# Transformer layer on eight cores: routed expert rows in 16 units of 256 and 16 of 128 by token, with part of the output projection moved into the last attention pair

## The chip, the cores and the metric

The kernel runs on the eight NeuronCores of one Trainium2 chip, one program on all of them, in one launch. The metric is the device time in microseconds of the slowest core. Cores 0 to 3 are on one die, cores 4 to 7 on the other.

## What is computed

One layer on x of 4 x 4096 x 1024: attention with 16 heads of 64, then a mixture of experts, each added to its input and followed by a layer norm. Each core owns 2048 query rows of one batch and has all 4096 rows of that batch as keys.

```python
Q, K = rmsnorm(x @ Wq), rmsnorm(x @ Wk);  V = x @ Wv        # 16 heads of 64
out = softmax(Q K^T / 8) V * sigmoid(gate) ;  out = out @ Wo
x = layernorm(x + out)
scores = sigmoid(x @ gate_w.T);  top 2 of 16 experts, weights normalised, times 2.5
x = layernorm(x + sum_e route_e * (silu(x w_gate_e) * (x w_up_e)) w_down_e
                + (silu(x ws_gate) * (x ws_up)) ws_down)
```

## The kernel before, in words

All five engines run their own instruction list, made from common lists of steps (ATT, LN1, FFN), and meet at semaphores. An engine does its steps in the order of the list.

**Attention (ATT).** Eight pairs of heads, for each 4 blocks of 512 queries by 32 tiles of 128 keys, so 1024 iterations n. One iteration is a score step "s" (L438, L441: two matmuls of 64 rows each), one exponential of 128x1024 on ScalarE (L560) into a ring of eight slots, and the "pv" matmuls (L464, L466), which are issued for four tiles at once on even n. On odd n come the pieces of the next pair's projections (L490, L528), at a price of 0.22 us each by the list's own estimate. The last pair (n from 896) has no next pair, so no pieces. At the end of a block VectorE evacuates the sums ("oev", L658), makes the reciprocal of the denominators ("epi1", "inv") and writes the gated result to OgT ("epi2", L686 to L693).

**Output projection and first layer norm (LN1).** For each of 16 tiles of 128 rows: "wo", 16 matmuls from OgT and Wo_s (L796) into two halves; "p1" adds them to xacc on VectorE (L837); "st" statistics (L841); two one-column activations Ln and Exp on ScalarE (L824, L826); "xb" writes the normalised bf16 tile x2b (L849); "xt" transposes it (L806) and "xe" copies it to x2T (L854); "sc" and "se" make the 16 expert scores (L814, L860). POOL normalises the fp32 tile xacc (L867). Two halves of psP are handed out to these steps in the order of the list.

**FFN.** NSH = 8 shared units of 256 rows, then NB = 31 routed units of 256 rows (a unit belongs to one expert; 31 is the most that rounding up each expert to 256 rows can need). "gu" is 64 matmuls of 128x256 (L1061) for gate and up, followed by Silu (L1101) and a product on VectorE (L1121); "xg" transposes two tiles of gathered rows (L1073); "dn" is 16 matmuls of 128x512 (L1085). The order on TensorE is gu k, xg k+1, dn k-1. For shared units VectorE adds the result to xacc (L1140), for routed ones ScalarE copies it to eo (L1109). The routing (routing_dve, L898 to L992, 40 operations on 128x256 and smaller) stands after the first shared unit: top 2, positions within each expert by two matmuls with triangular ones, destination rows, expert of each unit. Then POOL scatters the 16 tiles of x2b twice into xslot in DRAM (L1017, 32 indirect DMAs), which SP had filled with zeros. POOL fetches the three weights of each routed unit by an indirect DMA (L1158, L1161, L1164) into a ring of three slots, waiting until the unit that used the slot is done. SP loads the rows of each unit from xslot (L1174) and stores eo to eoslot (L1179). At the end POOL gathers, for each tile, the two expert results of each token (L1187, L1190), VectorE adds them (L1198, L1201), and ScalarE and VectorE do the last layer norm (L1223 to L1233).

## Time and profile before

| what | us |
|---|---|
| median of 3 runs | 1961.9 (1957.13 to 2015.62) |
| profiled execution, its time | 1940.15 |
| profiled execution, span of the slowest core (1) | 1938.6 |
| spans of cores 0 to 3 | 1924.4, 1938.6, 1932.4, 1937.6 |
| spans of cores 4 to 7 | 1889.5, 1898.0, 1887.1, 1898.3 |
| busy on core 1: TensorE, ScalarE, VectorE, POOL | 1671.7, 1271.0, 715.7, 312.4 |

The span runs from the first to the last instruction of a core. Busy time is the union of an engine's instructions, an average over stages that have different limits. The profile is one execution, so a sum made from its rows is a sum against 1940.15, not against the median. All stretches below are of core 1 unless the group names another, in us from the span's start.

### The profile page before, as it was taken

The page shows a single profiled execution, that of the slowest core. Times are in us where ns is not written, and L with a number is a line of the kernel's source. Part 1 is how long each engine was busy: PE and PEld are TensorE (multiplying, and loading weights), DVE is VectorE, ACT ScalarE, POOL GpSimd, SP SyncE. Part 2 cuts the span into 40 slices and gives each one's busy share as a digit, 9 for nine tenths or more (in the row PEclk, how much of TensorE's full clock was granted, in tenths as well). Part 3 has the DMA queues.
Part 4 walks back from the last instruction along what each step waited for, and adds up shares of the span by engine and source line. Part 5 has one row for each costly group of instructions (what it writes and reads, how often), then busy time and mean ns, then how long its engine had stood idle before and what let it go on. Part 6 is the DMA issues. An engine that isn't in the chain of part 4 may idle for free.

```text
span 1938.6 us, 38353 instructions; the slowest of 8 cores (1887.1 to 1938.6 us)
## 1 busy us (share of the span) xinstructions
PE 1671.7 (86%) x13348; PEld 848.0 (44%) x13348; DVE 715.7 (37%) x1176; ACT 1271.0 (66%) x1341; POOL 312.4 (16%) x268
## 2 busy tenths in 40 slices
PE   4799999999999999999999877785399989989850
PEld 2333434434434434434434433344177666766630
DVE  3433343443443433444434321684033211221127
ACT  0199999999999999999999999101001222222238
POOL 2010100100100100100000230574401222212135
PEclk9899999999999999999999999997699999999885
DMA  9999296195294293393000540301705999999958
GB/s 157 259 155 156 45 109 74 19 109 66 28 109 57 38 108 48 45 109 39 2 1 2 119 110 1 66 1 70 254 3 188 318 322 312 341 335 311 301 178 283
DMA packets 108246, 254.39 MB, mean 131 GB/s; under 512 B 8980, under 2 KB 59924, under 8 KB 95140
## 3 DMA queue, kind: packets, MB, share of 16 engines
q0 software_dynamic: 67984, 185.19, 48.3%
q1 hardware_dynamic: 40084, 66.76, 10.7%
q8 instruction: 120, 1.97, 0.4%
q14 instruction: 58, 0.48, 0.1%
HBM read 273.51 MB, written 99.61 MB: 192 GB/s over the span
## 4 chain that ended last, share of the span: by engine, by line
PE 73%; ACT 7%; DMA 7%; issue 6%; DVE 6%; DVEq 0%; SPq 0%; another core or an unknown queue 0%; ACTq 0%; POOL 0%; POOLq 0%
PE psS L438 12%; PE psS L1061 11%; PE psOb L464 10%; PE psOa L464 10%; PE psP L490 9%; PE psP L528 6%; DMA xg<-xslot 5%; ACT Pring L560 4%; PE psOa L1085 3%; PE psOb L1085 3%; PE psP L796 3%; PE psP L1073 1%; PE psP L513 1%; PE psP L503 1%; DVE Ob_sb L659 1%
## 5 line engine op out<-in xcount | busy, mean ns | idle before, releaser
L560 ACT ACTIVATE Pring<-psS,ecol 128x1024 bf16<-128x1024 f32 x1024 | 1085.8, 1122 | 38.9 <-PE psS L441 35.7
L438 PE MATMUL psS<-Q_sb,K_sb 64*128 64x512 bf16 x1024 | 389.6, 381 | 32.4 <-ACT Pring L560 32.2
L441 PE MATMUL psS<-Q_sb,K_sb 64*128 64x512 bf16 x1024 | 390.7, 383 | 0.0
L464 PE MATMUL psOa<-Pring,Vp 64*128 64x512 bf16 x1024 | 261.8, 376 | 12.6 <-DVE Ob_sb L659 9.9
L466 PE MATMUL psOb<-Pring,Vp 64*128 64x512 bf16 x1024 | 262.4, 376 | 0.0
L466 PE MATMUL psOa<-Pring,Vp 64*128 64x512 bf16 x1024 | 262.1, 376 | 0.0
L464 PE MATMUL psOb<-Pring,Vp 64*128 64x512 bf16 x1024 | 261.9, 376 | 0.1
L490 PE MATMUL psP<-xT,W_p 128*128 128x512 bf16 x768 | 227.5, 387 | 6.6 <-DVE Gq_sb L686 3.5
L438 PEld LDWEIGHTS psS<-Q_sb,K_sb 64*128 64x128 bf16 x1024 | 95.2, 93 | 255.6 <-issue 187.9
L1101 ACT ACTIVATE sil<-psS 128x1024 bf16<-128x1024 f32 x39 | 39.9, 1024 | 244.4 <-PE psS L1061 167.9
L1121 DVE TENSOR_TENSOR hbuf<-psS,sil 128x1024 bf16<-128x1024 f32 x39 | 47.8, 1225 | 367.3 <-PE psS L1061 363.3
L528 PE MATMUL psP<-W_p,xT 128*128 128x128 bf16 x2048 | 153.8, 220 | 7.0 <-DVE Gq_sb L686 4.0
L528 PEld LDWEIGHTS psP<-W_p,xT 128*128 128x128 bf16 x2048 | 119.6, 98 | 81.8 <-issue 74.1
L1109 ACT ACTIVATE eo<-psOa 128x512 bf16<-128x512 f32 x62 | 37.0, 597 | 170.1 <-PE psOa L1085 170.1
L464 PEld LDWEIGHTS psOa<-Pring,Vp 64*128 64x128 bf16 x1024 | 96.1, 94 | 98.6 <-issue 21.9
L464 PEld LDWEIGHTS psOb<-Pring,Vp 64*128 64x128 bf16 x1024 | 96.4, 94 | 86.4 <-issue 1.2
L632 DVE SCALAR_TENSOR_TENSOR stats<-psP,stats 24x512 f32<-24x512 f32 x88 | 59.6, 678 | 185.2 <-PE psP L503 185.2
L490 PEld LDWEIGHTS psP<-xT,W_p 128*128 128x128 bf16 x768 | 60.7, 98 | 153.4 <-issue 116.9
L725 POOL DMA_DIRECT2D W_p<-wqkv x6 | 3.3, 553 | 756.6 <-PE psP L528 672.4
L1061 PE MATMUL psS<-xgT,wA 128*128 128x256 bf16 x992 | 113.4, 273 | 0.1
L1061 PE MATMUL psS<-xgT,wB 128*128 128x256 bf16 x992 | 113.4, 273 | 0.0
L1061 PEld LDWEIGHTS psS<-xgT,wA 128*128 128x128 bf16 x992 | 97.0, 98 | 18.2 <-issue 0.9
(169 smaller groups left out, 2118.7 us busy)
## 6 DMA issues: line engine op xcount, KB each, us to landing
wg<-w_gate POOLq DMA_DIRECT2D x16, 1024.0 KB, 55.5
wu<-w_up POOLq DMA_DIRECT2D x16, 1024.0 KB, 50.7
wd<-w_down POOLq DMA_DIRECT2D x16, 1024.0 KB, 51.7
xslot<-zz SPq DMA_DIRECT2D x62, 256.0 KB, 7.6
xg<-xslot SPq DMA_DIRECT2D x62, 256.0 KB
eoslot<-eo SPq DMA_DIRECT2D x62, 256.0 KB
xT<-xTc POOLq DMA_DIRECT2D x8, 1024.0 KB, 38.1
xacc<-xkv SPq DMA_DIRECT2D x16, 512.0 KB, 21.1
```

The source lines that it names most:

```text
L438: t.matmul(psS[:, buf * 1024:buf * 1024 + 512], K_sb[wb][0:64, kof:kof + 128], Q_sb[wb][0:64, qof:qof + 512], start=True, stop=True, tile_ ...
L441: t.matmul(psS[:, buf * 1024 + 512:buf * 1024 + 1024], K_sb[wb][64:128, kof:kof + 128], Q_sb[wb][64:128, qof:qof + 512], start=True, stop= ...
L464: t.matmul(low[:], Vp[wb][0:64, lv:lv + 128], Pring[0:64, lp:lp + 512], start=begin, stop=end, tile_position=(0, 0))
L466: t.matmul(high[:], Vp[wb][64:128, hv:hv + 128], Pring[64:128, hp:hp + 512], start=begin, stop=end, tile_position=(64, 0)).then_inc(pv_don ...
L490: mm = t.matmul(X, W_p[:, woff + d * 128:woff + (d + 1) * 128], xT[:, tcx * 4096 + d * 512:tcx * 4096 + (d + 1) * 512], start=(d == 0), st ...
L528: mm = t.matmul(X[:, q * 128:(q + 1) * 128], xT[:, tb * 4096 + d * 512 + q * 128: tb * 4096 + d * 512 + (q + 1) * 128], W_p[:, woff + d * ...
L560: s.activation(Pring[:, slot * 1024:(slot + 1) * 1024], psS[:, buf * 1024:(buf + 1) * 1024], AF.Exp, bias=ecol[:], scale=0.125).then_inc(e ...
L632: v.scalar_tensor_tensor(stats[:], X[0:24, :], 1.0 / HD, stats[:], ALU.mult, ALU.add).then_inc(psp_free[b], 1)
L796: mm = t.matmul(X, OgT[:, d * NQ + g * 128:d * NQ + (g + 1) * 128], Wo_s[:, d * D + hh * 512:d * D + (hh + 1) * 512], start=(d == 0), stop ...
L1061: mm = t.matmul(psS[:, part * 1024 + mc * BLK:part * 1024 + (mc + 1) * BLK], w[:, d * M + mc * 128:d * M + (mc + 1) * 128], rows, start=(d ...
L1085: mm = t.matmul(psE[hh][:], hbuf[k % 2][:, mc * BLK + tl * 128:mc * BLK + (tl + 1) * 128], wD[r][:, mc * D + hh * 512:mc * D + (hh + 1) * ...
L1121: v.tensor_tensor(hbuf[k % 2][:], psS[:, 1024:2048], sil[k % 2][:], ALU.mult).then_inc(h_done, 1)
```

## The change

Five things are changed together.

- **Routed units.** 16 units of 256 rows and 16 of 128. An expert gets one large unit for each 256 rows with more than 128 in the last, and a small one for a rest of up to 128. Shared units stay as they are. Tiles of 128 places: 48 for 62.
- **Rows by token.** Neither a zero fill nor a scatter of x2b. SP stores x2b by token to xrow; a table of tokens by place is made by 32 matmuls of one-hot matrices ("r5" to "r8", "rt"); POOL gathers each tile's rows from xrow and scatters eo to yrow by token and rank. Places without a token, and units without an expert, get an index beyond the bound, which the DMA leaves out. At the end SP loads plain rows of yrow. One table w16 holds all three weights of an expert, and one indirect DMA fetches them. All the indirect DMAs are POOL's: for unit b, send b-3, weights b, rows b+1.
- **Projection.** After the "epi2" of each of the first three blocks of the last pair its four tiles are cut into pieces, and up to 0.9 us of them by the list's estimate follow each odd iteration. What is left of tiles 0 to 11 comes after the last block.
- **Tiles 12 to 15** stand in the FFN list behind gu 0, dn 0 and dn 1.
- **Routing** is cut into steps r0 to r9 (and rm, rt on TensorE), spread over shared units 3 to 7. x2b has two buffers for sixteen.

```diff
 BLK = 256
-
-NB = (2 * NQ + E * (BLK - 1)) // BLK
+HALF = 128
+NBIG = (2 * NQ) // BLK
+NSMALL = E
+NB = NBIG + NSMALL
...
+def routed_units():
+
+    for i in range(NBIG):
+        yield i, (2 * i, 2 * i + 1)
+    for j in range(NSMALL):
+        yield NBIG + j, (2 * NBIG + j,)
+
+UNITS = list(routed_units())
+TILES = [(b, h, place) for b, (_, places) in enumerate(UNITS) for h, place in enumerate(places)]
+FIRST_TILE = [sum(len(p) for _, p in UNITS[:b]) for b in range(NB + 1)]
...
-                yield ("epi2", ended.pop())
+                blk = ended.pop()
+                yield ("epi2", blk)
+                if blk >= NQC * (NP - 1):
+                    g = 4 * (blk - NQC * (NP - 1))
+                    outproj += ln1_pieces(g, g + 4)
             yield from now
+            cost = 0.0
+            while outproj and cost + outproj[0][0] < 0.9:
+                c, step = outproj.pop(0)
+                cost += c
+                yield step
...
+def ln1_pieces(low, high):
+
+    for i in range(low, high + 3):
+        for hh in range(2):
+            for part in range(2):
+                if i < high:
+                    yield 0.43, ("wo", i, hh, part)
+            if hh == 0 and low <= i - 2 < high:
+                yield 0.5, ("xt", i - 2)
+                yield 0.0, ("xe", i - 2)
+            if hh == 1 and low <= i - 3:
+                yield 0.45, ("sc", i - 3)
+                yield 0.0, ("se", i - 3)
+            if hh == 1 and low <= i - 1 < high:
+                yield 0.0, ("sr", i - 1)
+            for part in range(2, 4):
+                if i < high:
+                    yield 0.43, ("wo", i, hh, part)
+            if i < high:
+                yield 0.0, ("p1", i, hh)
+        if i < high:
+            yield 0.0, ("st", i)
+        if low <= i - 1 < high:
+            yield 0.0, ("xb", i - 1)
+
+ROUTE_AT = {3: (("r0",), ("r1",)), 4: (("rm",), ("r2",), ("r3",)), 5: (("r4",), ("r5",), ("r6",)),
+            6: (("r7",), ("rt",), ("r8",)), 7: (("r9",),)}
...
+    late = [step for _, step in ln1_pieces(NT - 4, NT)]
+    mid = late.index(("wo", NT - 2, 0, 0))
+    end = late.index(("xb", NT - 1)) + 1
     for k in range(NU):
         yield ("gu", k)
         if k == 0:
-            yield ("route",)
+            yield from late[:mid]
+        if k >= 1:
+            yield from ROUTE_AT.get(k, ())[:1]
         if NSH <= k + 1 < NU:
-            yield ("xg", k + 1 - NSH, 0)
-            yield ("xg", k + 1 - NSH, 1)
+            for h in range(len(UNITS[k + 1 - NSH][1])):
+                yield ("xg", k + 1 - NSH, h)
         if k >= 1:
             yield ("dn", k - 1)
+            yield from ROUTE_AT.get(k, ())[1:]
+        if k == 1:
+            yield from late[mid:end]
+        if k == 2:
+            yield from late[end:]
...
-    xslot = nc.dram_tensor("xslot", [NB * BLK, D], BF16, kind="Internal").ap()
-    eoslot = nc.dram_tensor("eoslot", [NB * BLK, D], BF16, kind="Internal").ap()
-    wg16 = nc.dram_tensor("wg16", [E * 128, DC * M], BF16, kind="Internal").ap()
-    wu16 = nc.dram_tensor("wu16", [E * 128, DC * M], BF16, kind="Internal").ap()
-    wd16 = nc.dram_tensor("wd16", [E * 128, 4 * D], BF16, kind="Internal").ap()
+    xrow = nc.dram_tensor("xrow", [NQ, D], BF16, kind="Internal").ap()
+    yrow = nc.dram_tensor("yrow", [2 * NQ, D], BF16, kind="Internal").ap()
+    w16 = nc.dram_tensor("w16", [E * 128, 3 * DC * M], BF16, kind="Internal").ap()
...
+                    g.dma_start(out=WS[0][:, 8192:12288].rearrange("p (m j) -> p m j", m=4),
+                                in_=ws_down.rearrange("(m p) j -> p m j", p=128)).then_inc(shd_in, 16)
+                    for i in range(NT):
...
-            for zi in range(NB * BLK // 128):
-                y.dma_start(out=xslot[zi * 128:(zi + 1) * 128, :].rearrange(
-                    "p (k j) -> p k j", k=2),
-                    in_=zz[:].unsqueeze(1).broadcast_to([128, 2, 512])).then_inc(zeros_out, 16)
...
+            for i in range(NT):
+                y.wait_ge(x2b_done, i + 1)
+                y.dma_start(out=xrow[i * 128:(i + 1) * 128, :], in_=x2b[i % 2][:]
+                            ).then_inc(xrow_out[i % 2], 16)
...
+            if step[0] == "sr":
+                g = step[1]
+                s.wait_ge(mv_op, 2 * g + 2)
+                s.activation(mvc(g, 3), mvc(g, 2), AF.Ln).then_inc(rs_op, 1)
+                s.wait_ge(rs_op, 2 * g + 1)
+                s.activation(mvc(g, 4), mvc(g, 3), AF.Exp, scale=-0.5).then_inc(rs_op, 1)
...
+            elif part == "r4":
+                by_unit = rbig[:].rearrange("p (u e) -> p u e", e=E)
+                v.tensor_tensor(by_unit, pend.unsqueeze(1).broadcast_to([128, NB, E]),
+                                rcv(RC_A, NB).unsqueeze(2).broadcast_to([128, NB, E]),
+                                ALU.is_le).then_inc(tab_op, 1)
...
+                v.tensor_copy(wix[:], unit).then_inc(wix_set, 1)
+            elif part in ("r5", "r6"):
+                r = 0 if part == "r5" else 1
                 if r == 0:
...
+                v.tensor_tensor(
+                    ohp[:, r * 2048:(r + 1) * 2048].rearrange("p (g j) -> p g j", j=128),
+                    rcol[:, r * NT:(r + 1) * NT].unsqueeze(2).broadcast_to([128, NT, 128]),
+                    rcv(RC_I, 128).unsqueeze(1).broadcast_to([128, NT, 128]),
+                    ALU.is_equal).then_inc(ohp_set, 1)
+            elif part == "r7":
+                cols = vals[:].rearrange("p (g c) -> p g c", c=2 * NPLACE)
+                low, high = cols[:, :, 0:NPLACE], cols[:, :, NPLACE:2 * NPLACE]
+                v.tensor_tensor(high, qcol.unsqueeze(2).broadcast_to([128, 2 * NT, NPLACE]),
+                                rcv(RC_I, NPLACE).unsqueeze(1).broadcast_to([128, 2 * NT, NPLACE]),
+                                ALU.is_equal).then_inc(vals_set, 1)
+                v.wait_ge(vals_set, 1)
...
+                v.tensor_copy(oix[:], row).then_inc(tab_set, 1)
...
+            elif part == "rt":
+                X, b, k = bank(("tab",))
+                t.wait_ge(psp_free[b], k)
+                t.wait_ge(ohp_set, 2)
+                t.wait_ge(vals_set, 3)
...
+                mm.then_inc(psp_full[b], 1)
...
+                        psp_evacuated(t, ("xg", k - NSH, n // HALF - 1))
+                        t.wait_ge(wf_in[slot(k)], 16 * ((k - NSH) // WR + 1))
...
+        def fetch_weights(p, b, last):
+
+            unit_id, r = UNITS[b][0], (b + 1) % WR
+            if b == 0:
+                p.wait_ge(stage_out, 16 * NSTAGE)
+                p.wait_ge(wix_set, 1)
+                p.wait_ge(pv_done, 2 * NIT)
+            elif b == 1:
+                p.wait_ge(r12_set, 2)
+                p.wait_ge(tab_set, 2)
+            else:
+                p.wait_ge(dn_mm, FIRST_Q[NSH + b - 2])
+            p.indirect_dma_start(out=WS[r][:], out_offset=None, in_=w16,
+                                 in_offset=IndirectOffsetOnAxis(wix[:, unit_id:unit_id + 1], 0),
+                                 bounds_check=last[0], oob_is_err=False).then_inc(wf_in[r], 16)
+
+        def fetch_rows(p, b, last):
+
+            for q in range(FIRST_TILE[b], FIRST_TILE[b + 1]):
+                place = TILES[q][2]
+                if q == 0:
+                    p.wait_ge(tab_set, 2)
+                    for i in range(2):
+                        p.wait_ge(xrow_out[i], 16 * (NT // 2))
+                    psp_end(p, ("wo", NT - 1, 1))
+                if q >= 4:
+                    psp_end(p, ("xg",) + TILES[q - 4][0:2])
+                p.indirect_dma_start(out=xg[q % 4][:], out_offset=None, in_=xrow,
+                                     in_offset=IndirectOffsetOnAxis(gix[:, place:place + 1], 0),
+                                     bounds_check=last[1], oob_is_err=False).then_inc(xg_in[q % 4], 16)
+
+        def send_rows(p, b, last):
+
+            for q in range(FIRST_TILE[b], FIRST_TILE[b + 1]):
+                place = TILES[q][2]
+                p.wait_ge(eo_ev, 2 * q + 2)
+                p.indirect_dma_start(out=yrow,
+                                     out_offset=IndirectOffsetOnAxis(oix[:, place:place + 1], 0),
+                                     in_=eo[q % 4][:], in_offset=None, bounds_check=last[2],
+                                     oob_is_err=False).then_inc(eo_out[q % 4], 16)
 
         def ffn_pool(p):
...
+            last = [p.to_reg(n - 1) for n in (E * 128, NQ, 2 * NQ)]
+            for b in range(NB + 3):
+                if b >= 3:
+                    send_rows(p, b - 3, last)
+                if b < NB:
+                    fetch_weights(p, b, last)
                 if b == 0:
...
+                    fetch_rows(p, 0, last)
+                if b + 1 < NB:
+                    fetch_rows(p, b + 1, last)
...
+            for i in range(4):
+                y.wait_ge(eo_out[i], 16 * len(range(i, len(TILES), 4)))
+            for g in range(NT):
+                y.dma_start(out=ga[g][:], in_=yrow[g * 128:(g + 1) * 128, :]).then_inc(gab_in[g], 16)
+                y.dma_start(out=gb[g][:], in_=yrow[NQ + g * 128:NQ + (g + 1) * 128, :]
+                            ).then_inc(gab_in[g], 16)
...
```

r0 and r1 are the first 13 operations of the old routing. r2 (21 operations on up to 128x256) finds large and small units by expert, r3 (12, on up to 128x256) the place of each token, r4 (11, four of them on 128x512) the expert of each unit, r8 (8) turns the table into indices, r9 (5) the weights of the two experts.

## Rows read from the trace of the kernel before

**Rows 1.** Spans and clocks by core.
```profile
core 1: 1938.6 us, clock 0.951
...
core 4: 1889.5 us, clock 0.964
```

**Rows 2.** Windows, core 1: us, busy by engine, granted clock, DMA share, GB/s.
```profile
1090.00:1219.00 129.00, 95.73 (x764) 45.41 (x762) 26.86 (x36) 125.63 (x125) 29.75 (x14) 1.00 0.38 83
...
1460.00:1871.00 411.00, 376.10 (x2984) 274.06 (x2984) 79.21 (x99) 105.79 (x155) 81.44 (x87) 0.95 0.88 298
```

**Rows 3.** Costliest groups of the page; groups of 1219 to 1316.
```profile
L560 ACT ACTIVATE Pring<-psS,ecol 128x1024 bf16<-128x1024 f32 x1024 | 1085.8, 1122 | 38.9 <-PE psS L441 35.7
...
L824 ACT ACTIVATE mv<-mv 128x1 f32<-128x1 f32 x16 | 3.2, 203 | 85.9 <-DVE mv L846 85.9
```

**Rows 4.** Chain that ended last: start, length, what.
```profile
1244.49 3.63 PE psP L796 x16
1249.82 3.63 PE psP L796 x16
...
1303.28 3.63 PE psP L796 x16
...
1316.46 8.46 PE psS L1061 x64
```

**Rows 5.** Timeline of TensorE in pair 4, one slot.
```profile
706.83 0.39 PE L438 MATMUL psS<-Q_sb,K_sb 64*128 64x512 bf16 x1
708.23 0.82 PE L490 MATMUL psP<-xT,W_p 128*128 128x512 bf16 x3
708.99 0.39 PE L438 MATMUL psS<-Q_sb,K_sb 64*128 64x512 bf16 x1
```

**Rows 6.** Timeline of the routing: first, a 496-element, last operation.
```profile
1326.16 0.57 DVE L898 TENSOR_REDUCE rs<-rt 128x16 f32<-128x256 f32 x1
...
1340.13 0.67 DVE L967 TENSOR_TENSOR rbig<-rs,rc_s 128x496 f32<-128x496 f32 x1
...
1343.41 0.17 DVE L992 SCALAR_TENSOR_TENSOR r<-rs,rs 128x16 f32<-128x16 f32 x1
```

**Rows 7.** Timeline of core 1 in the crawl; windows of core 5.
```profile
1367.92 0.37 PE L1061 MATMUL psS<-x2T,wA 128*128 128x256 bf16 x1 [2.54 <-issue]
...
1397.29 1.02 ACT L1101 ACTIVATE sil<-psS 128x1024 bf16<-128x1024 f32 x1 [55.56 <-remote]
...
1352.00:1396.00 44.00, 42.34 (x322) 30.97 (x320) 15.17 (x20) 4.04 (x5) 26.83 (x28) 1.00 0.70 259
```

**Rows 8.** Chain: shared units, then routed units.
```profile
1416.80 7.00 PE psS L1061 x64
...
1427.81 7.00 PE psS L1061 x64
...
1485.72 6.99 PE psS L1061 x64
1497.19 6.99 PE psS L1061 x64
```

**Rows 9.** Windows of the routed stage, core 1.
```profile
1515.00:1521.00 6.00, 2.37 (x26) 1.74 (x24) 2.25 (x3) 0.00 (x0) 0.00 (x0) 0.96 1.00 367
...
1742.00:1746.00 4.00, 4.00 (x17) 1.85 (x16) 0.69 (x1) 0.60 (x1) 0.00 (x0) 0.52 0.78 326
...
1600.00:1700.00 100.00, 94.71 (x763) 69.48 (x761) 17.82 (x22) 27.30 (x40) 22.47 (x24) 0.97 0.97 325
```

**Rows 10.** Timeline of a POOL scatter; chain in the prologue.
```profile
1345.22 0.96 POOL L1017 DMA_INDIRECT xslot<-x2b,fti  x1 [0.27 <-issue]
...
49.30 1.91 PE psP L528 x32
```

**Rows 11.** Timeline of the end: last copy, first sum.
```profile
1869.12 0.60 ACT L1109 ACTIVATE eo<-psOb 128x512 bf16<-128x512 f32 x1 [0.21 <-PE psOb L1085]
...
1878.71 1.30 DVE L1198 SCALAR_TENSOR_TENSOR xacc<-ga,r,xacc 128x1024 f32<-128x1024 bf16 x1 [15.75 <-DMA gb<-eoslot,fti]
```

More of the change, by code:

```diff
@@ L99, in attention_steps @@
     yield ("s", 0)
[L100 removed]
+    pieces, chunks, mapping, sent, ended, outproj = [], 0, 0, 0, [], []
     for n in range(NIT + LAG):
@@ L535, in attention_pe @@
                         mm.then_inc(psp_full[b], 1)
+                elif kind in LN1_KINDS:
+                    ln1_pe(t, step)
                 elif kind == "gate":
@@ L651, in attention_dve @@
                         ALU.add).then_inc(psp_free[b], 1)
+                elif kind in LN1_KINDS:
+                    ln1_dve(v, step)
                 elif kind == "oev":
@@ new lines, in ln1_pe @@
+        def ln1_pe(t, step):
+            kind, g = step[0], step[1]
+            if kind == "wo":
+                _, g, hh, part = step
+                X, b, k = bank(step[:3])
+                if part == 0:
+                    t.wait_ge(wo_in, 16)
+                    t.wait_ge(psp_free[b], k)
+                    t.wait_ge(og_done, 2 * (NP * NQC - NQC + g // 4 + 1))
+                for d in (2 * part, 2 * part + 1):
+                    mm = t.matmul(X, OgT[:, d * NQ + g * 128:d * NQ + (g + 1) * 128],
+                                  Wo_s[:, d * D + hh * 512:d * D + (hh + 1) * 512],
+                                  start=(d == 0), stop=(d == DC - 1))
+                if part == 3:
+                    mm.then_inc(psp_full[b], 1)
+            elif kind == "xt":
+                _, b, k = bank(step)
+                t.wait_ge(setup_in, 48)
+                t.wait_ge(psp_free[b], k)
+                t.wait_ge(x2b_done, g + 1)
+                for d in range(DC):
+                    mm = t.transpose(PSL16[b][:, d * 128:(d + 1) * 128],
+                                     x2b[g % 2][:, d * 128:(d + 1) * 128], id_b[:])
+                mm.then_inc(psp_full[b], 1)
+            elif kind == "sc":
+                X, b, k = bank(step)
+                t.wait_ge(psp_free[b], k)
+                psp_evacuated(t, ("xt", g))
+                for d in range(DC):
+                    mm = t.matmul(X[:, 0:E], x2T[:, d * NQ + g * 128:d * NQ + (g + 1) * 128],
+                                  gwT_s[:, d * E:(d + 1) * E],
+                                  start=(d == 0), stop=(d == DC - 1))
+                mm.then_inc(psp_full[b], 1)
```

746 lines of the change are left out of this document (360 added, 386 removed).

## The prediction, made before the changed kernel was timed

> **What bounds the kernel now.** I read the spans by core first, then the busy time by stretch, then the chain that ended last, and only then single stretches of the timeline. Core 1 has the longest span, 1938.6 us, core 4 has 1889.5 [rows 1]. Core 1 has five stages. Up to 1219 it is attention. ScalarE's exponentials set the pace: 1024 of them, 38.9 us of idle time in all [rows 3]; in the last head pair, from 1090 on, ScalarE is busy 125.6 of 129 us while TensorE has only 95.7 us of work [rows 2]. From 1219.2 to 1316.5 TensorE alone is on the chain: output projection, 5.33 us per 128-row tile, of which 3.63 is matmul [rows 4]. From 1316.5 to 1461.9 it is the shared FFN of 8 units, with two holes in it: VectorE's routing runs from 1326.2 to 1343.4 with TensorE mostly waiting [rows 6], and then a crawl, in which a matmul of 0.37 us comes every 2.9 us and the next Silu waits 55.6 us. Core 5, on the other die, does 42.3 us of matmul in the same 44 us [rows 7]. Only the 32 row scatters are new in that time. From 1461.9 to 1869 come 31 routed units, and the last 69.6 us are the final layer norm.
>
> A shared unit undisturbed takes 11.0 us and a routed one 11.5 [rows 8], but 31 routed units took 407 us, 13.1 each. The chain gives the difference to transfers of xg, and in the middle of the stage the DMA engines are 97% busy at 325 GB/s [rows 9]. A unit moves 3 x 1.05 MB of weights and 4 x 0.26 MB of rows, 4.19 MB; over 13.1 us that is 320 GB/s. So the routed stage is bound by bytes, not by TensorE.
>
> **Part 1, the output projection in the last pair.** Walking the step list: tiles 0 to 7 are issued before the last exponential, 8 to 11 after it (33 of the 96 quarter pieces, too few slots being left), 12 to 15 in the FFN. Inside attention a slot is two exponentials, 2 x 1.097 = 2.19 us. With three projection matmuls in it the slot of an earlier pair took TensorE 2.16 us [rows 5]; two "wo" pieces are four matmuls, so some 2.36 us, 0.17 over the limit, in about 31 slots: 5 us. Eight "sr" steps add two activations of 0.20 us [rows 3] and a dependency each to ScalarE, partly in time that it now waits anyway: 2 us. VectorE's evacuation of a finished block can now stand behind a bn_stats: 1 us. Together **+8 us** (0 if TensorE's gaps take it, 15 if nothing overlaps).
> After attention, TensorE reaches the transpose of tile 7, which waits until VectorE has done the end of the last block and the normalisation of tile 7: seven operations of some 0.7 us, one of 1.9, one of 0.8 and their dependencies, an estimate of 9.3 us that the old order filled with tile 0; then 4 x 5.33 = 21.3, then the same tail as before, 9.5 us from the last projection to the first FFN unit [rows 4]. 40 us for 97.3: **-57 us** (-45 to -65).
>
> **Part 2, the shared FFN with four tiles and the routing in it.** Eight units at 11.0 are 88. Four tiles add 4 x 3.4 of projection, 3.4 of transposes and scores, and about 7 of waits for the layer-norm chain: 24. The 17 us hole goes, but VectorE now works ahead of the additions on which TensorE's down projection waits. Small operations take 0.17 to 0.7 us [rows 6]; by count r0 costs 2.8, r2+r3+r4 are some 16 us where VectorE has 7 free, so 9, r7 (three passes over 1536 elements, by the 0.67 us for 496) 5, r1, r5, r6 and r8 fit under a gate/up of 7 us. The two extra matmul groups on TensorE and the first row gathers add 5. Total 88 + 24 + 22 = 134 for 145.4: **-11 us**. The crawl is in the 145.4, and I count it as gone, since the burst of scatters goes. Without it (core 4's kind) this part would be a loss of 33. The bounds are 113 (no stall) and 155 (every routing operation exposed).
> Waits added: x2b has two buffers, so the normalisation of tile g waits for the store of g-2; behind it on VectorE are the evacuations that TensorE needs. A store of 0.26 MB has two tiles (10.7 us) to land: hidden; uncovered it would be 2 us per tile.
>
> **Part 3, the routed units.** Running the reference's router on its inputs, every expert of every core gets between 219 and 301 rows. So all 16 large units are full, 6 to 9 of the 16 small ones hold rows (1 to 45 each; core 1: 8), and the others' indices lie outside the table. Their DMAs move nothing. Weights are fetched 24 times instead of 31, and rows moved are 4096 in and out instead of 7936: 92 MB for 130.
> Large unit: the same 4.19 MB, at 322 GB/s 13.0 us; the first three are prefetched, 11.5. 34.5 + 13 x 13.0 = 204. Between rows, the ends are 11.5 (TensorE) and 14.6: row transfers issued by POOL go out every 0.96 + 0.27 = 1.23 us [rows 10], 213 GB/s, which makes 4.9 us of the 3.3 that a unit's 1.05 MB of rows take at 322.
> Small unit with rows: 3.2 MB, 10.0 us. TensorE needs 6.0: 64 matmuls of 128 columns at 0.06 us (32 in 1.91 [rows 10]) are 3.8, a transpose group 0.5, 8 down matmuls 1.7. 8 x 10.0 = 80. Empty unit: TensorE's 6.1, as POOL's three issues are 3.7: 8 x 6.1 = 49. Stage: 204 + 80 + 49 = 333 for 407: **-74 us**. POOL now issues five DMAs per large unit in one order: send b-3, weights b, rows b+1. 5 x 1.23 = 6.2 of 13 us, hidden. Behind its wait for eo of unit b-3 stand the weights of b, which start some 3 us later than before and for which gate/up waits as a whole. This cover is thin: each microsecond without it is half a microsecond per unit, as two fetches are in flight.
> The Trainium skill, "DMA: Bandwidth & Descriptors", section "Anatomy of one DMA — SWDGE (gpsimd) path", fits a transfer with 2.0 us plus bytes over 436 GB/s. By that a 3.15 MB fetch is estimated at 9.2 us and large units would be TensorE's. The trace shows 367 GB/s for 6 us and 325 over 100 us [rows 9], so the sum stays with 322; a stage at the faster rate is rival A.
>
> **Part 4, the end.** The results are read directly instead of through 32 indirect gathers. From the last eo copy (1869.1) to the first sum (1878.7) were 9.6 us [rows 11]; direct loads save about **4**. What follows has the same operations as before. The zero fill, gone from the first 100 us, is on no chain: 0.
>
> **Sum.** +8 -57 -11 -74 -4 = -138. 1938.6 - 138 = 1801 as a span, 1802 as a time (the profiled execution is 1940.2, 1.6 over its span). The median of the runs shown is 1961.9, 21.7 above the profiled one, though the runs are of one program. If it is a longer crawl, it goes with the crawl; if not, it stays. I take half: 1802 + 11 = 1813.
>
> **Rivals.**
> A. The transfers aren't the limit. One descriptor row of 24 KB for three of 8 KB, and one queue, reach the 367 GB/s of the best stretch [rows 9]: 11.4 us per large unit, so TensorE's 11.5, and 8.8 for a small one. 16 x 11.5 + 8 x 8.8 + 49 = 303, 30 less: **1783**. For it: the stretch exists. Against: 100 us together did not hold it.
> B. Small and empty units cost what full ones do. The chain send, fetch, gather on POOL takes each of the 16 small units 12 us: 192 for 129, +63: **1876**. For it: every DMA hangs on one in-order queue and passes two waits. Against: an empty one waits for POOL's 3.7 us only.
> C. The crawl follows row DMAs, not bursts. 32 scatters came with 45 us lost, 1.4 each [rows 7]; 96 gathers and scatters would cost 134: **1947**, no measurable change. For it: the same kind of transfer. Against: on core 5 the same 32 scatters cost TensorE nothing.
> D. TensorE at its low level. After a wait of 5.5 us its clock stood at 0.52 for 4 us [rows 9]. If the waits in each routed unit kept it there, a large unit would be 22.8 us and a small one 12: 16 x 22.8 + 16 x 12 = 557, +224: **2037**, slower. It decides from about two thirds of the routed stage at the low level. Against: the stage had such waits before and its mean was 0.95 [rows 2].
>
> **Chances.** Forecast 0.57, A 0.15, B 0.19, C 0.05, D 0.04. The range takes in A, the upper bounds of parts 2 and 3 and most of B, and leaves out C and D: 1765 to 1885. Faster by over 2% (below 1923; 2% is what a measurement can tell here) holds all but C and D: 0.91; same 0.05; slower 0.04.
>
> **What would show it.** Right: exponentials without new gaps over 0.2 us in the last pair until some 1226; the first shared gate matmul near 1268; no matmuls 2.9 us apart; the first routed gate matmul near 1402; large units 13 us apart with DMA share over 0.9, then eight at 10, then eight at 6 with an idle DMA; the last output 66 us after the last down projection. Wrong: small units all alike (B), matmuls of 0.37 us spread out while gathers run (C), a clock near 0.5 in the routed stage (D), or more than 150 us from first shared to first routed unit.

## The result, and the profile after

| | before | changed |
|---|---|---|
| median of the runs | 1988.8 us (4) | 1885.1 us (4; 1880.2 to 1887.1) |
| ratio, with 95% interval | | 0.9616 (0.9578 to 0.9655) |
| profiled execution | 1940.2 us | 1880.2 us |
| longest span in it | 1938.6 us, core 1 | 1878.7 us, core 7 |

The change makes the kernel 3.8% faster (3.5 to 4.2); 7.6% was forecast. The time, 1885.07 us, is 72 us above the forecast and just past the upper end of its range, 1885. In some executions, the profiled one of before among them, the cores of one die ran long at a lower clock; the ratios compare the other, undisturbed ones (here 1957.1 and 1961.9 us for before), and where few of these are left I list them.

By stage, against core 1 of before [rows 1, 2], from the first and last starts of the lines that bound a stage (last exponential, first gate matmul of a shared and of a routed unit, last eo copy, end):

| us | before, core 1 | forecast | after, core 1 | after, core 7 |
|---|---|---|---|---|
| attention, to the last exponential | 1216.3 | +8 | 1249.2 (+32.9) | 1243.7 |
| to the first shared gate matmul | 100.1 | -57 | 52.1 (-48.0) | 52.6 |
| shared FFN | 145.5 | -11 | 137.0 (-8.5) | 142.5 |
| routed units | 407.2 | -74 | 355.8 (-51.4) | 371.6 |
| the end | 69.5 | -4 | 67.7 (-1.8) | 68.3 |

Each step has the forecast's sign, and two miss by over 20 us. Core 1 is one of the four cores that had the crawl before. Cores 0 to 3 got 62 to 77 us shorter, but cores 4 to 7, which had no crawl, only 15 to 33 us: there the shared FFN grew from 99 us to 139 to 143. So a good part of the gain of the slowest core is the crawl that is gone. First, the attention of core 1. The waits of 1124 to 1250:

```profile
DVE xacc L880 <- PE psP L840: 39.5, 14, 6.0
...
PE psP L840 <- DVE OgT L746: 11.3, 1, 11.3
```

and its timelines of VectorE and of GpSimd (POOL):

```profile
1135.42 9.35 DVE L744 TENSOR_TENSOR OgT<-Oa_sb,Gq_sb 64x512 bf16<-64x512 f32 x1 [0.24 <-DVE Gq_sb L739]
1144.81 0.69 DVE L746 TENSOR_TENSOR OgT<-Ob_sb,Gq_sb 64x512 bf16<-64x512 f32 x1
...
1123.49 20.75 POOL L798 TENSOR_TENSOR xacc<-xacc,bob 128x1024 f32<-128x1024 f32 x9
```

TensorE's first projection piece waits 11.3 us for the gated product. Its first half takes VectorE 9.35 us, the second, of the same shape, 0.69: the first starts inside GpSimd's run of bias additions and ends 0.5 us behind that run, which ends at 1144.2. The kernel before had these additions at the same place, on core 1:

```profile
1128.02 6.96 POOL L743 TENSOR_TENSOR xacc<-xacc,bob 128x1024 f32<-128x1024 f32 x3 [0.58 <-DMA xacc<-xkv]
1132.99 2.54 DVE L691 TENSOR_TENSOR OgT<-Oa_sb,Gq_sb 64x512 bf16<-64x512 f32 x1 [0.24 <-DVE Gq_sb L686]
```

There twelve of them ran between 1100.8 and 1135.0 with pauses for transfers, the product took 2.54 us, and no projection piece waited for it. The change makes them sixteen in one run, which starts later, and puts the pieces right behind the product.

The windows of core 7, as [rows 2, 9], and then its chain through one routed unit:

```profile
1440.00:1560.00 120.00, 114.75 (x785) 79.69 (x783) 22.01 (x28) 24.91 (x36) 36.61 (x36) 0.79 0.71 270
1570.00:1660.00 90.00, 79.23 (x609) 57.56 (x607) 14.51 (x18) 21.32 (x32) 31.89 (x32) 0.92 0.75 279
```

```profile
1598.07 0.88 PE psOb L1220 x4
...
1599.03 0.61 ACT eo L1252
...
1600.41 0.35 POOL yrow L1328
...
1601.69 12.62 DMA WS<-w,wix
1614.31 0.14 issue
1614.45 9.94 PE psS L1195 x64
```

The forecast read the stage as bound by bytes, with the DMA engines over 0.9 busy. They are at 0.71 and 0.75, and 270 GB/s is not 325 [rows 9]. The chain shows why: the down projection of unit b-3 ends at 1598.9, its result is copied, GpSimd issues two scatters, and at 1601.7 the weight fetch begins, 12.6 us. Gate and up wait for the whole fetch, and then run 9.94 us, which at the full clock are 7.0 [rows 8]. In the earlier window TensorE is busy 96% of the time at a mean granted clock of 0.79. That is a stretch at 0.81 with short falls to the low level; before had only the two levels, 1.0 and 0.5 of 2.4 GHz.

The group of exponentials of core 7 shows the added waits of the attention (last figures: idle time before them), as in [rows 3]:

```profile
L610 ACT ACTIVATE Pring<-psS,ecol 128x1024 bf16<-128x1024 f32 x1024 | 1092.2, 1116 | 57.2 <-PE psS L489 53.0
```

18 us more of idle time and 6 more of busy time than on core 1 before, of the 25 by which core 7's attention ends later than its own of before (1218.6).

The mean time of one routed unit (first gate matmul to first gate matmul, mean over the 8 cores of a profile) is what the experiments are read by:

| us per unit | forecast | changed | again (r5) | e1 and e2 (r8) | e1, zero weights (r6) | r8, routing earlier (r11) |
|---|---|---|---|---|---|---|
| 16 large | 12.7 | 13.9 | 14.4 | 13.5 | 12.7 | 13.1 |
| small with rows | 10.0 | 11.2 | 11.3 | 10.7 | 10.6 | 10.6 |
| empty | 6.1 | 6.4 | 6.5 | 6.2 | 6.2 | 6.2 |

### The profile page after: what moved, and what is told of

Read it like the earlier page. It is cut to its first block, busy times and chain, and to the rows that moved or that the text cites. A ratio compares the mean times of both kernels' runs of the same rounds, so it can differ in the third digit from the quotient of the medians.

```text
span 1878.7 us, 37825 instructions; the slowest of 8 cores (1850.9 to 1878.7 us)
## 1 busy us (share of the span) xinstructions
PE 1630.2 (87%) x13220; PEld 806.6 (43%) x13220; DVE 714.1 (38%) x1198; ACT 1259.6 (67%) x1319; POOL 283.8 (15%) x239
## 4 chain that ended last, share of the span: by engine, by line
PE 74%; DVE 8%; DMA 8%; issue 6%; ACT 3%; DVEq 0%; POOL 0%; another core or an unknown queue 0%; SPq 0%; ACTq 0%; POOLq 0%
PE psS L486 13%; PE psOa L512 11%; PE psOb L512 11%; PE psS L1195 10%; PE psP L538 9%; PE psP L576 7%; DMA WS<-w,wix 6%; PE psP L840 3%; PE psOa L1220 2%; PE psOb L1220 2%; ACT Pring L610 2%; PE psP L561 1%; DVE Ob_sb L712 1%; PE psP L551 1%; DVE Oa_sb L711 1%
## 5 line engine op out<-in xcount | busy, mean ns | idle before, releaser
L486 PE MATMUL psS<-Q_sb,K_sb 64*128 64x512 bf16 x1024 | 391.4, 383 | 11.4 <-ACT Pring L610 11.2
L512 PE MATMUL psOa<-Pring,Vp 64*128 64x512 bf16 x1024 | 264.8, 379 | 12.6 <-DVE Ob_sb L712 11.1
L1195 PE MATMUL psS<-xgT,WS 128*128 128x256 bf16 (+1 forms) x2048 | 204.9, 269 | 44.8 <-DMA WS<-w,wix 38.9
L1195 PEld LDWEIGHTS psS<-xgT,WS 128*128 128x128 bf16 x2048 | 177.1, 107 | 79.9 <-issue 57.4
L1244 ACT ACTIVATE sil<-psS 128x1024 bf16<-128x1024 f32 (+1 forms) x40 | 34.1, 853 | 221.7 <-PE psS L1195 214.4
L1267 DVE TENSOR_TENSOR hbuf<-psS,sil 128x1024 bf16<-128x1024 f32 (+1 forms) x40 | 40.5, 1011 | 344.0 <-PE psS L1195 305.6
L512 PEld LDWEIGHTS psOb<-Pring,Vp 64*128 64x128 bf16 x1024 | 96.5, 94 | 89.0 <-issue 0.8
L1252 ACT ACTIVATE eo<-psOa 128x512 bf16<-128x512 f32 x48 | 28.7, 597 | 124.9 <-PE psOa L1220 121.2
L514 PEld LDWEIGHTS psOb<-Pring,Vp 64*128 64x128 bf16 x1024 | 96.8, 95 | 0.0
```

What stands on the lines that cost most here:

```text
L486: t.matmul(psS[:, buf * 1024:buf * 1024 + 512], K_sb[wb][0:64, kof:kof + 128], Q_sb[wb][0:64, qof:qof + 512], start=True, stop=True, tile_ ...
L512: t.matmul(low[:], Vp[wb][0:64, lv:lv + 128], Pring[0:64, lp:lp + 512], start=begin, stop=end, tile_position=(0, 0))
L514: t.matmul(high[:], Vp[wb][64:128, hv:hv + 128], Pring[64:128, hp:hp + 512], start=begin, stop=end, tile_position=(64, 0)).then_inc(pv_don ...
L1195: mm = t.matmul(psS[:, part * 1024 + mc * n:part * 1024 + (mc + 1) * n], W[:, at:at + 128], rows, start=(d == 0), stop=(d == DC - 1))
L1267: v.tensor_tensor(hbuf[k % 2][:, 0:4 * n], psS[:, 1024:1024 + 4 * n], sil[k % 2][:, 0:4 * n], ALU.mult).then_inc(h_done, 1)
```

## The experiments

Four groups (e1 to e4, r5 to r8, r9 to r12, r13 to r15), with before timed beside each: 1950.2, 1958.6, 1958.0 and 1944.9 us in the median of all its executions. The last group ran on another chip than the first three, so its times are compared with theirs best by the ratios to before.

**e1: weights first.** In `ffn_pool`:

```diff
             for b in range(NB + 3):
-                if b >= 3:
-                    send_rows(p, b - 3, last)
                 if b < NB:
                     fetch_weights(p, b, last)
+                if b >= 3:
+                    send_rows(p, b - 3, last)
```

> One edit in POOL's order: the weights of unit b are fetched before the results of unit b-3 are sent, not behind them. Theory (the routed stage is bound by the latency of one weight fetch, with TensorE's work of one unit beside it): the fetch now starts about 3 us after the down projection of b-3 ends and lands 12.5 us later; the edit takes 2.5 to 3 us from that chain, half of it per unit since two fetches are in flight, so 25 units x 1.4 = 35 us, and the matmuls slowed behind each wait get some of theirs back: 35 to 50 us faster than the changed kernel. Rival (bytes, or POOL's total of issues, bind): the order of the same transfers changes nothing, within 5 us.

1869.1 us, 0.9574 of before (0.9505 to 0.9643): 16 us less than the changed kernel, where 35 to 50 were expected, and the two intervals overlap, so this run alone doesn't settle it (r14 beside r11 does). Routed stages 343 to 350 us on cores 0 to 3, 359 to 368 on the others. The first nine large units took 13.6 us or more each on all eight cores, not 13.0, the later ones 13.1 in the mean, which led to the clock.

**e2: GpSimd's additions wait.** In `attention_pool`:

```diff
                     for i in range(NT):
+                        if i == 8:
+                            g.wait_ge(og_done, 2 * (NQC * (NP - 1) + 1))
                         g.wait_ge(bob_in, 16)
```

> One wait in POOL: the additions of the output bias to tiles 8 to 15 wait until the result of the first block of the last pair is written to OgT. Theory (VectorE's product with two SBUF inputs is held up by POOL's additions, 1.1 to 9.6 us for a 0.68 us operation, and the projection pieces right behind it make TensorE wait): the product takes 0.7 us on all cores, TensorE's wait of 5 to 11.5 us shrinks to about 1.5, 5 to 8 us faster. Rival (the product waits for something else, or later waits swallow the gain): the product stays long, or the time moves by less than 2 us.

Undisturbed executions 1876.6 and 1884.9. Attention ended at 1235 to 1238 us, 3 to 11 earlier (7 in the mean over the cores). VectorE's product (L744, all five of core 1; min, median and max in ns), and TensorE's wait for it:

```profile
L744 DVE TENSOR_TENSOR OgT<-Oa_sb,Gq_sb x5: 682/684/1125, 1102.4 to 1249.7; 64x512 bf16<-64x512 f32 x5
```
```profile
PE psP L842 <- DVE OgT L746: 2.7, 1, 2.7
```

The longest is 1.13 us for 9.35, the wait 2.7 for 11.3: GpSimd's additions were the cause of this wait. The kernel's time shows no clear gain by itself, as the routed stages of this profile were longer (360 to 386 us for 352 to 372).

**e3: projection after the attention.** `while outproj and ...` made `while False and outproj and ...`, so that every piece comes after the last exponential.

> No projection piece is issued inside attention; all of tiles 0 to 11 come behind its last block, in three groups of four. It isolates what moving tiles 0 to 7 in is worth. Theory (the gain was mostly spent on longer slots, waits at the block ends and the held-up product): attention ends near 1218 as before, the first shared unit starts near 1304 for 1296, so only 5 to 12 us slower than the changed kernel. Rival (the move pays what its matmul time says, 8 tiles x 5.3 us): 35 to 43 us slower.

Undisturbed 1924.9 and 1932.0. Attention ended at 1217 to 1220 us, as before, and the first gate matmul came at 1323 to 1330 for 1292 to 1301: having tiles 0 to 7 in the attention is worth some 30 us by that mark. The time is 40 to 47 us more than the changed kernel's, where 5 to 12 were expected: close to the rival's 35 to 43, with a longer routed stage on cores 4 and 5 (393 to 395 us) in it. The forecast's +8 - 57 = -49 is another comparison, with before. There the first gate matmul comes 21 us earlier in the mean over the cores (1317 to 1297), as the twelve tiles of e3 take 106 to 112 us where the sixteen of before take 98 to 102.

**e4: three fetches.** Three tables, three issues of 1.05 MB and three semaphores a unit, in the old order.

> The three weights of a unit are again three tables, three fetches and three semaphores, behind the sends as in the changed kernel; row transfers unchanged. Theory (gate/up waits for all 3.15 MB where a third would do): gate starts up to 6 us earlier than now against 2.6 us more of issues on POOL; the wait at gate disappears, a smaller one may show ahead of the down projection; 15 to 30 us faster. Rival (bytes bind, or POOL's issues bind): no change or up to 10 us slower.

One undisturbed execution, 1888.2 us: nothing gained, for 15 to 30 us expected. Large units took 13.3 us, but empty ones 9.2 in the mean and up to 11.2 on a core, with two issues more on GpSimd.

**r5: the changed kernel again.**

> The changed kernel itself, with nothing edited, as the yardstick for the other runs. Expected: 1885 us (1875 to 1895), with the attention ending at 1240 to 1249 us, about 52 us from there to the shared FFN, 137 to 143 us of shared FFN and 350 to 372 us of routed units. Theory to be tested with it: the granted clock stands at about 0.81 for some 150 us from about 1405 us in some pairs of cores (in the first profile of this kernel cores 6 and 7 alone), and the routed stage of such a core is 10 to 16 us longer than that of a core of the same run without it. Rival: the longer routed stage of cores 6 and 7 came from their own routing alone (9 small units with rows on core 7, 7 on cores 0 and 6), and cores with and without the stretch don't differ once that is taken off (5 us for each small unit with rows).

1891.1 us, 0.9664 (0.9562 to 0.9767). My expectation on the clock failed: cores 2 to 7 had the stretch at 0.81, cores 0 and 1 not, and these had routed stages of 370 and 377 us, longer than cores 2 and 3 (363, 368). While the order of the fetches sets the pace, the stretch costs little. (Core 7 fetched weights for 7 small units, not for the 9 of the expectation: its trace has 2944 packets of 24 KB, 23 fetches of 128. Core 4 has the 9.)

**r6: zeros for weights,** on e1. The host passes zeros for the six expert and shared weight arrays.

> The kernel with the weights fetched first, and zeros in place of the values of all expert and shared FFN weights: the same instructions, the same bytes, the same routing; the FFN's part of the output is left out by it. Theory (the stretch at 0.81 depends on what the TensorE array switches, so zeros don't bring it): no core shows a clock of 0.81 between 1400 and 1570 us, the first ten large units take 11.5 to 12.6 us each in place of 13.7 us, the routed stage is 15 to 25 us shorter than in the weights-first run (343 to 368 us there), and the whole some 1845 to 1855 us. Rival (the stretch follows from how busy the engine is, whatever the values): all eight cores show 0.81 from about 1405 us again, units of 13.7 us, 1865 to 1872 us. Second rival (units are bound by the weight fetch, the clock only fills the wait): no 0.81, but units at 12.6 to 14 us with PE waiting for the weights, and less than 8 us gained.

1853.5 us; no core at 0.81; routed stages 327 to 346 us. Core 7, the same windows as above:

```profile
1440.00:1560.00 120.00, 110.99 (x900) 80.53 (x897) 26.77 (x34) 29.52 (x43) 43.72 (x43) 0.99 0.86 310
1570.00:1660.00 90.00, 79.13 (x673) 57.10 (x669) 16.50 (x21) 23.98 (x37) 31.64 (x31) 0.96 0.89 318
```

In 120 us TensorE does 900 matmuls for 785, and the DMA engines move 310 GB/s. With the order and the clock out of the way the large unit takes 12.7 us, the forecast's figure, at a DMA share of 0.86 to 0.89 where over 0.9 was forecast.

**r7: ten small units,** on the changed kernel. `NRUN = NBIG + 10` in place of `NB` where units are run.

> The changed kernel with the last 6 of the 16 units of 128 rows left out (no core has rows for more than 9 of them with these inputs, so nothing of this output is lost; with other inputs it could be). It prices the empty units. Theory: each costs what its own TensorE work and its in-order waits take, 5.7 us (core 1) to 7.1 us (core 7), so the kernel gets 34 to 43 us shorter: about 1847 us. Rival B of the prediction in a weaker form (the empties stand behind the last real units' sends and would be partly hidden by them): less than 20 us, 1865 us or more.

1840.9 us, 0.9401 (0.9311 to 0.9491): 50 us less than r5 for six empty units, where their own length explains 39.

**r8: e1 and e2 together.**

> Both edits in one kernel: the weights of a unit fetched ahead of the rows sent three units back, and GpSimd's bias additions from tile 8 on held back until the block's product is through on VectorE. Theory: the two act in different stages and add up: attention ends at 1235 to 1238 us (5 to 8 us earlier than in the changed kernel), routed stage 343 to 368 us, so 12 to 20 us less than the changed kernel in the same batch, about 1867 us. Rival: what the first gains is lost again, because both only bring TensorE's dense stretch forward and with it the stretch at 0.81; then at most 8 us less.

1855.5 us, 0.9465 (0.9374 to 0.9556): 36 us less than r5, for 12 to 20 expected. Attention 1236 to 1238, routed 340 to 355 us for 363 to 383.

**r9: zeros on cores 2, 3, 5 and 7,** on e1.

> The weights-first kernel, with real expert and shared weights on cores 0, 1, 4 and 6 and zeros on 2, 3, 5 and 7 (on those four the FFN's part of the output is left out). All instructions and bytes are the same everywhere. It asks who has to be dense for the stretch at 0.81. Theory: the count of cores of a die that switch their arrays decides: two of the four in each die carry values here, so none shows 0.81. Rival: it is decided by pairs (in two profiles cores 6 and 7 alone, or all but 0 and 1, had it, always both cores of a pair and from the same time on): then cores 0 and 1 show it from about 1405 us, and 4 to 7 don't.

One execution, 1857.4 us. Cores 0, 2 and 4 from 1440 to 1560 us:

```profile
1440.00:1560.00 120.00, 119.81 (x835) 84.14 (x834) 23.23 (x31) 28.31 (x41) 43.19 (x43) 0.81 0.78 284
```
```profile
1440.00:1560.00 120.00, 106.97 (x824) 77.46 (x831) 24.34 (x31) 27.30 (x40) 39.64 (x39) 0.93 0.82 286
```
```profile
1440.00:1560.00 120.00, 109.28 (x873) 79.20 (x880) 26.21 (x34) 30.71 (x45) 44.53 (x44) 0.99 0.86 308
```

Only cores 0 and 1, both with values, had 0.81 (core 2's 0.93 are short falls to the low level after waits). The rival holds: the stretch goes by pairs, and one pair is enough.

**r10: r8 with three fetches.**

> Weights first, the additions held back, and each unit's 3.15 MB fetched by three issues of 1.05 MB with a semaphore each (gate, up, down). Theory (after weights first, the fetch queue's bytes set the pace once the clock is back at 1.0: 12.6 us for 3.15 MB and rows): splitting changes nothing of the bytes, so the large units stay at 13.7 us while the clock is 0.81 and at 12.3 to 12.8 us after it, and the time is within 6 us of 1855 us; the units of 128 rows may gain 1 us each where gate/up wait for a whole fetch. Rival (latency of the whole fetch still counts): routed stage 12 us shorter or more, 1843 us or less. Second rival (two more issues of 1.3 us a unit on GpSimd's queue hurt the small and empty units): 16 empties and small units 1 to 2 us longer each, 1865 to 1885 us.

Undisturbed 1892.5 and 1907.1, for r8's 1855.5: the second rival. Large units gain nothing (13.7 for 13.5), empties on cores 4 to 7 take 8.9 to 9.6 us for 6.4 to 6.8. GpSimd's timeline on core 4 shows one empty unit:

```profile
1770.53 1.00 POOL L1311 DMA_INDIRECT WS<-w,wix  x1 [3.59 <-PE psOb L1226]
1771.84 0.99 POOL L1311 DMA_INDIRECT WS<-w,wix  x1 [0.30 <-issue]
1773.13 0.99 POOL L1311 DMA_INDIRECT WS<-w,wix  x1 [0.30 <-issue]
1774.43 1.04 POOL L1337 DMA_INDIRECT yrow<-eo,oix  x1 [0.30 <-issue]
1775.77 1.03 POOL L1328 DMA_INDIRECT xg<-xrow,gix  x1 [0.31 <-issue]
```

Five issues, 6.3 us, and a wait for TensorE: rival B's chain, which three issues keep short.

**r11: routing earlier,** on r8. r0 and r1 at the end of step 2, and:

```diff
-ROUTE_AT = {3: (("r0",), ("r1",)), 4: (("rm",), ("r2",), ("r3",)), 5: (("r4",), ("r5",), ("r6",)),
-            6: (("r7",), ("rt",), ("r8",)), 7: (("r9",),)}
+ROUTE_AT = {3: (("rm",), ("r2",), ("r3",)), 4: (("nop",), ("r4",), ("r5",)),
+            5: (("nop",), ("r6",), ("r7",)), 6: (("rt",), ("r8",)), 7: (("r9",),)}
```

> Weights first and additions held back, and VectorE's routing pieces one shared unit earlier and all of them behind the down projection's additions rather than ahead of them (r0 and r1 with unit 2, r2 and r3 with 3, r4 and r5 with 4, r6 and r7 with 5, r8 with 6). Theory (TensorE waits for an addition that stands behind a routing piece; behind the additions VectorE has some 7 us free in each unit): the exposed part falls from about 17 us to about 7, so the shared FFN takes 127 to 132 us in place of 139 to 141, and the kernel 8 to 12 us less than 1855 us. Rival (the whole routing chain is exposed wherever it stands, because VectorE's own work is the bound): no more than 3 us.

1836.4 us, 0.9404 (0.9316 to 0.9493), 19 us less than r8 for 8 to 12 expected; shared FFN 128 to 129 us, 11 less than in r8. The routed stages got 6 us shorter too, in the mean. In the changed kernel, on core 7's VectorE, the additions of a down projection stand behind r4's last operation; in r11 behind the hidden product:

```profile
1398.64 0.18 DVE L1073 CAST wix<-rs 128x32 int32<-128x32 f32 x1
1398.81 0.69 DVE L1288 TENSOR_TENSOR xacc<-xacc,psOa 128x512 f32<-128x512 f32 x1
```
```profile
1374.90 1.22 DVE L1271 TENSOR_TENSOR hbuf<-psS,sil 128x1024 bf16<-128x1024 f32 x1
1376.05 0.68 DVE L1292 TENSOR_TENSOR xacc<-xacc,psOa 128x512 f32<-128x512 f32 x1
```

And no core had 0.81 any more, with weights of full value. Core 7 in the two windows:

```profile
1440.00:1560.00 120.00, 108.60 (x873) 78.67 (x872) 22.40 (x29) 31.80 (x48) 45.82 (x45) 0.99 0.92 321
1570.00:1660.00 90.00, 71.92 (x645) 52.22 (x644) 14.53 (x20) 22.53 (x35) 31.95 (x32) 0.96 0.90 318
```

DMA share 0.92 and 321 GB/s: this is the stage that the forecast described.

**r12: r8 with ten small units.**

> Weights first, additions held back, and the last 6 of the 16 units of 128 rows left out (they are empty on all cores with these inputs). Theory: the parts add up: 1855 us less 6 x 5.7 to 6.5 = 34 to 39 us, about 1818 us. Rival: in the changed kernel the 6 units were worth 50 us (7 to 8 each), part of which was run-to-run; then less than 30 us here, 1825 us or more.

1818.3 us, 0.9326 (0.924 to 0.9412): 37 us less than r8, as expected, so part of r7's 50 lay in r5's spread.

**r13: projection held back two slots,** on r11. `hold = n + 4` where pieces are added, and `n >= hold` in their loop.

> The kernel of r11 (weights first, additions held back, routing earlier), and in the last pair the projection pieces of a group start two slots after the block's gate product instead of right behind it. Theory: TensorE's first piece waits for VectorE's product (a slot of 4.8 us in place of 2.1 or so with the additions held back) and then runs two slots at half clock; with two slots in between it doesn't wait, and the attention ends 3 to 6 us earlier, at 1231 to 1234 us, for three groups, less what the four lost slots (of 48) push behind the attention (about 3.5 us of matmuls): 0 to 3 us gained in all. Rival: the wait only moves to the next thing that needs VectorE (the tile's x2b), and the attention ends where it did, 1236 to 1239 us, with the time the same or some 3 us longer.

Undisturbed 1835.6, 1843.4 and 1851.2, ratio 0.949 (0.9394 to 0.9586). The attention ended at 1229 to 1232 us, 7 earlier than in r11, and the first gate matmul came 58 to 59 us after it in place of 50 to 53: no gain. The wait is real, but what is pushed behind the attention costs as much.

**r14: routing earlier alone,** on the changed kernel.

> The changed kernel with nothing but VectorE's routing pieces one unit earlier and behind the additions. Theory A (exposed pieces): shared FFN 128 to 130 us in place of 137 to 142, so 9 to 12 us less than the changed kernel (1885 and 1891 us), 1875 to 1881 us. On the clock: if the edit itself takes the stretch at 0.81 away, no core of this profile shows it, and the large units take 14 to 15 us by the order of the fetches alone. If the stretch is a matter of the moment, some pairs show it, as in the two profiles of the changed kernel (one and three pairs of four).

1872.1 us, 0.9612 (0.9572 to 0.9651). Shared FFN 128 to 130 us; no core at 0.81; large units 13.9 us, paced by the order of the fetches, as theory A has it. The stage is shorter, but the ratio is that of the changed kernel (0.9616, and 0.9664 in r5), so no gain of the whole is shown for this edit alone. Beside r11 it gives the cleanest price of the order of the fetches, as neither has the stretch at 0.81: large units 13.9 and 13.1 us, routed stages 349 to 378 and 328 to 362, 20 us in the mean over the cores (r11's held additions act in the attention).

**r15: r11 with ten small units.**

> The kernel of r11 with the last 6 of the units of 128 rows left out (empty on all cores with these inputs). Theory: 1836 less 35 to 38 us as r12 against r8: 1798 to 1803 us. It is the fastest of this study, and its parts are independent. Rival: the six empties hide something at the end (the last sends) once the rest is tighter; then 1808 us or more.

1803.8 us, 0.9298 (0.9248 to 0.9348), the fastest, at the upper end of what was expected. It relies on no core needing more than ten small units; r11 does for any input what the changed kernel does.

## Why the prediction was right and wrong

The direction held and each term has its sign, but core 1 saved 77 us where 138 were forecast. No rival came true as a whole: the units differ in cost as described (B), no crawl came (C), the clock of the routed stage was near 0.9 and not 0.5 (D). On core 1 the terms miss by 24.9 (attention), 9.0, 2.5, 22.6 and 2.2, together 61 us; core 7 is 17 longer than core 1; and the median lies 4.8 above the profiled execution where 11 was added.

- **Part 1, the slot.** Right: a slot with four projection matmuls took 2.37 us, 2.36 forecast, as the chain of core 7 shows by its starts:

```profile
1149.93 0.97 PE psP L840 x4
1152.30 0.97 PE psP L840 x4
1154.67 0.97 PE psP L840 x4
```

- **Part 1, "+8" (15 if nothing overlaps).** This is one of the two failed steps: it counted what the projection adds to TensorE and ScalarE and put at nothing the wait of the first piece for the gated product, and what GpSimd's additions do to that product. Measured +25 on core 7, +33 on core 1, +29 in the mean over the cores. About 7 us of the mean are the product held up by GpSimd's additions (e2: attention ends at 1237.6 for 1245.0); 7 more are pieces issued while their product isn't there yet, and holding them back only moves the 7 us behind the attention (r13: 1230.2). The 14 that are left, for the 8 forecast, are only read from the trace: the longer slots, waits for tile normalisations (2.7 us before a transpose group on core 7) and slots at half clock after such waits.
- **Part 1, "40 for 97.3".** 52, a term that was too small by 12. The estimate of 9.3 us before tile 8 came out at 18 (last exponential 1243.7, 36 projection matmuls in a row from 1261.6 on core 7), and those 36 took 10.0 us for 7.8, at the low level at first. No experiment isolates this.
- **Part 2, 134.** 137 to 142.5. The crawl is gone on all cores, as the burst is. That the burst made it is not isolated: five things changed at once, and one trace of before, with the crawl on one die, is all there is of it. The way in which routing stalls TensorE, and its place, were right: moving the pieces behind the additions made this stage 9 to 12 us shorter (r11, r14), where about 22 had been put down for routing and the groups around it. The price on the other die was named and paid: its cores needed 99 us for this part before, and 139 to 143 now.
- **Part 3, "hidden. ... This cover is thin".** The second failed step. The text names the chain (eo of b-3, then the weights of b, 3 us later) and its price, half a microsecond for each, and then costs it at nothing. 3 x 0.5 x 13 is 20 us. The runs show that much: from r14 to r11 the routed stage got 20 us shorter, with no stretch at 0.81 in either, and from r5 to r8 the large units got 15 us shorter and the small ones 5. The bytes bound itself comes out once the fetch is issued in time: 12.7 us in r6, 13.1 in r11 (DMA share 0.90 to 0.92 on core 7), for 12.7.
- **Part 3, the clock.** Not foreseen in this form: 0.81 on cores 6 and 7 for 150 us. From e1 to r6, the same program with and without it, large units go from 13.6 to 12.7 us, 14 us for the 16, and it matters once the order is mended.
- **Part 3, small and empty units.** Forecast 10.0 and 6.1, measured 11.2 and 6.4; of the small ones' 1.2, weights first gives 0.6.
- **Part 4.** -1.8 on core 1 for -4: from the last copy to the first sum there were still 8.5 us on core 7.

That the time came out near rival B's 1876 is chance: B's mechanism did not appear.

What stays open: how the last 14 us of the attention divide; what made the crawl; why r11's order keeps the clock up; why empty units take 5.7 to 6.1 us on cores 0 to 3 and 6.4 to 7.3 on cores 4 to 7 (changed, r5, r8).

## What to carry to other kernels

Where a queue does several jobs in a fixed order, put first the job that someone waits for, and give its delay a price even when the stage seems bound by bytes: a byte bound holds only if the fetch is issued in time. When work is moved, look at what it will wait for and at what else runs at its new place on each engine, GpSimd's SBUF reads beside VectorE's included. And before reading a pace as an engine's or the DMA's limit, look at the granted clock of that stretch, on all cores.

## What the runs showed of the hardware

**A third clock level.** The granted clock stood at 0.81, between the levels of 1.2 and 2.4 GHz, from some 1400 to 1565 us: in the changed kernel on 2 cores of 8, and on 6 in its second profile, in e1, e2, e4, r7, r8, r10 and r12 on all 8, in e3 on 4 (1435 to 1599), in r9 on 2; in before and in the routed stages of r6, r11, r13, r14 and r15 on none. It always took both cores of a pair (0 and 1, 2 and 3, ...). Before the clock fell to it TensorE had worked through most of the shared FFN; r11 and r14 have the same matmuls there with shorter stalls, and don't get it. The Trainium skill, "TensorE: Matmul & The Clock Gate", section "Seeing it yourself", describes a current limiter that takes a die to 13/16 of the clock, depends on data and isn't tripped by zeros: 13/16 is this 0.81, and r6 agrees on the zeros. It also says that a third busy core of the die trips it for the whole die and that it holds while the load lasts. Here the measurement decides otherwise: in r9 it came on cores 0 and 1 with zeros on 2 and 3, it spared the other pair of the die, and in e4 it ended while TensorE went on. Core 0 of e4, during and after it:

```profile
1440.00:1560.00 120.00, 119.81 (x834) 84.03 (x833) 23.49 (x31) 28.32 (x41) 59.53 (x59) 0.81 0.78 282
1565.00:1660.00 95.00, 85.35 (x744) 62.03 (x742) 15.44 (x19) 25.66 (x39) 52.73 (x52) 1.00 0.94 326
```

**VectorE held up by GpSimd.** A product with both inputs in SBUF took 9.35 us in place of 0.68 while GpSimd ran additions of 2.3 us each. The Trainium skill, "SBUF — State Buffer", section "Who interferes with whom", says that a VectorE instruction with two SBUF inputs contends with a GpSimd instruction that reads SBUF, and calls the shared port pair an exclusive lock. The trace and e2 agree. How long it holds is longer than one instruction here: on core 1 the product was held for almost four additions in a row, to the end of the run at 1144.2. It is not so every time: on cores 3 and 4 the two halves took at most 1.3 and 2.7 us beside the same additions.
